# Scaling the residual rows on ScalarE instead of VectorE, in a fused attention and expert layer

## The edit

VectorE no longer writes the scaled rows. It computes `shift = -mean * rstd` for the two row tiles of a unit, one instruction of 128x2. ScalarE writes each row tile of `x2a` as `rstd * res + shift`, one activation each, in the step after the one in which VectorE made the shift, ahead of the other work that it does there behind the exponentials. VectorE's residual addition of the next unit waits until ScalarE has read `res`.

```diff
+        shift = sb("shift", [P, 2, 2], F32)
...
# ScalarE, step s, behind the exponentials and merged_high
+                for what, i in after_step(s - 2):
+                    if what == "WO":
+                        act.wait_ge(shift_done, i + 1)
+                        for t in range(2):
+                            act.activation(x2a[:, 2 * i + t, 0:D], res[:, t, :], ACT.Identity, bias=shift[:, i % 2, t:t + 1],
+                                           scale=rstd[:, t:t + 1]).then_inc(x2_done, 1)
                 for what, i in after_step(s - 1):
...
# VectorE, residual
                     if what == "WO":
+                        if i >= 1:
+                            ve.wait_ge(x2_done, 2 * i)
                         ve.wait_ge(spare_filled, count(what, i))
...
# VectorE, end of the step
                         ve.wait_ge(rstd_done, i + 1)
-                        for t in range(2):
-                            ve.tensor_scalar(x2a[:, 2 * i + t, 0:D], res[:, t, :], mv[:, t, 0:1], rstd[:, t:t + 1],
-                                             ALU.subtract, ALU.mult).then_inc(x2_done, 1)
+                        ve.scalar_tensor_tensor(out=shift[:, i % 2], in0=mv[:, 0:2, 0], scalar=-1.0, in1=rstd[:, 0:2],
+                                                op0=ALU.mult, op1=ALU.mult).then_inc(shift_done, 1)
```

More of the change, by code:

```diff
@@ L278, in layer_kernel @@
         bo_added = sem("bo_added")
-        var_done, rstd_done, x2_done, x2b_done = map(sem, ("var_done", "rstd_done", "x2_done", "x2b_done"))
+        var_done, rstd_done, shift_done, x2_done, x2b_done = map(sem, ("var_done", "rstd_done", "shift_done", "x2_done", "x2b_done"))
         gap_done, egap_done, label_done = map(sem, ("gap_done", "egap_done", "label_done"))
```

## The program it belongs to

```python
x = layernorm(x + attention(x, Wq, bq, Wk, bk, Wv, bv, Wo, bo))   # band of 33 keys, 16 heads of 8
x = layernorm(x + ffn(x, Wg, bg, W1, W2, W3))                     # 8 experts, top 2, capacity 320
def layernorm(x, eps=1e-5):                                       # no gain, no bias
    m, v = mean(x), var(x)                                        # over the 128 columns
    return (x - m) / sqrt(v + eps)
```

## The kernel as it stood

| | |
|---|---|
| Time, median of 3 | 287.31 us (287.05 to 288.36) |
| The profiled execution | 286.11 us, span 284.3 us |
| VectorE (DVE) busy | 203.4 us, 72% |
| TensorE (PE) busy | 176.8 us, 62% |
| GpSimd (POOL) busy | 150.9 us, 53% |
| ScalarE (ACT) busy | 127.6 us, 45% |
| Chain that ended last | DVE 32%, issue 21%, POOL 18%, PE 10%, DMA 8%, ACT 4% |
| of it by line | POOL L548 8%, POOL L500 7%, DVE L755 5%, DVE L877 (`x2a`) 2% |

### Profiler output for the unedited kernel

The page is one execution under the profiler, slowest core; times in us unless marked ns, Lnnn a source line. Parts: engine busy times, 40 slices in busy tenths (PEclk is TensorE's granted clock), DMA queues, the critical chain, the costliest instruction groups (busy, mean ns, idle before and its releaser), DMA issues.

```text
span 284.3 us, 5090 instructions
## 1 busy us (share of the span) xinstructions
PE 176.8 (62%) x1680; PEld 137.4 (48%) x1680; DVE 203.4 (72%) x649; ACT 127.6 (45%) x261; POOL 150.9 (53%) x203
## 2 busy tenths in 40 slices
PE   1348969779795796979665522003399999991000
PEld 1024637457563574757454411003299999980000
DVE  1336498998999989998989864843966777771382
ACT  3225665836465363746333201930146666550034
POOL 8036343633274752578345676889901453347382
PEclk9999577955559575555955555555569999996555
DMA  6368499857002590001000010113001111001744
GB/s 178 123 194 222 149 271 335 259 144 247 0 25 80 132 306 21 3 9 30 11 30 20 19 53 25 39 36 95 0 1 29 52 56 55 24 23 42 213 108 126
DMA packets 30249, 26.90 MB, mean 95 GB/s; under 512 B 2704, under 2 KB 26512, under 8 KB 30096
## 3 DMA queue, kind: packets, MB, share of 16 engines
q1 hardware_dynamic: 26160, 22.09, 26.5%
q0 software_dynamic: 1792, 3.44, 3.7%
q10 hardware_dynamic: 2272, 1.05, 1.3%
HBM read 16.84 MB, written 11.06 MB: 98 GB/s over the span
## 4 chain that ended last, share of the span: by engine, by line
DVE 32%; issue 21%; POOL 18%; PE 10%; DMA 8%; ACT 4%; SPq 3%; ACTq 1%; POOLq 0%; DVEq 0%
POOL returned L548 8%; POOL dispatched L500 7%; DVE oc L755 5%; DVE nmax L836 3%; DVE ret L900 3%; DVE vx_lo L729 2%; SPq L363 2%; DVE qx L736 2%; DMA y<-returned 2%; DVE x2a L877 2%; DVE qk_lo L722 1%; DMA qk_bias<-w_proj 1%; PE s_bank L969 1%; PE s_bank L975 1%; PE t_bank L995 1%
## 5 line engine op out<-in xcount | busy, mean ns | idle before, releaser
L320 POOL TENSOR_TENSOR p_lo<-p,p_hi 128x512 f16<-128x512 f32 x21 | 24.3, 1160 | 30.8 <-ACT p_hi L622 26.5
L548 POOL DMA_INDIRECT returned<-ye,ret x24 | 22.6, 940 | 34.1 <-DVE ye L909 28.9
L621 ACT ACTIVATE p<-t_bank 128x512 f32<-128x512 f32 x32 | 19.0, 592 | 38.3 <-PE t_bank L995 38.2
L755 DVE TENSOR_TENSOR oc<-o_bank,rden 32x64 f32<-32x64 f32 x128 | 28.0, 219 | 1.6
L990 PE MATMUL t_bank<-mT,aux 96*128 96x128 bf16 x128 | 18.2, 291 | 14.3 <-DVE mT L833 14.3
L836 DVE TENSOR_REDUCE nmax<-s_bank 128x8 f32<-128x512 f32 x32 | 21.8, 685 | 5.5 <-PE s_bank L975 5.0
L665 ACT ACTIVATE gate<-s_bank 128x320 f32<-128x320 f32 x32 | 14.0, 437 | 23.2 <-PE t_bank L1129 23.2
L919 DVE TENSOR_TENSOR h<-gate,t_bank 128x320 f32<-128x320 f32 x32 | 15.4, 483 | 12.6 <-ACT gate L665 12.6
L465 POOL TENSOR_SCALAR qx<-q,f32c 96x512 f16<-96x512 f16 x24 | 16.8, 707 | 12.7 <-DMA q<-qk_parts 12.5
L969 PE MATMUL s_bank<-half 32*128 32x512 bf16 x32 | 16.8, 525 | 9.7 <-DMA k<-qk_parts 7.6
L1012 PE MATMUL o_bank<-vx_hi,p_hi 128*128 128x66 f16 x128 | 21.5, 232 | 1.4 <-DVE p_lo L320 1.1
(11 more groups left out here) (153 smaller groups left out, 607.8 us busy)
## 6 DMA issues: line engine op xcount, KB each, us to landing
w_raw<-W SPq DMA_DIRECT2D x24, 256.0 KB, 5.3
qk_parts<-qk_hi SPq DMA_DIRECT2D x8, 256.0 KB, 2.2
returned<-zero SPq DMA_DIRECT2D x1, 2048.0 KB, 13.8
y<-returned SPq DMA_DIRECT2D x8, 256.0 KB, 4.5
q<-qk_parts SPq DMA_DIRECT2D x12, 128.0 KB, 2.8
k<-qk_parts SPq DMA_DIRECT2D x12, 128.0 KB, 2.9
dispatched<-c_disp SPq DMA_DIRECT2D x1, 1300.0 KB, 7.7
xe<-dispatched SPq DMA_DIRECT2D x8, 130.0 KB, 2.2
```

Source lines behind the costliest of these rows:

```text
L320: engine.tensor_tensor(p_lo[:, n % 2, :], p32[:, n % 2, :], p_hi[:, n % 2, :], ALU.subtract).then_inc(p_lo_done[n % 2], 1)
L548: gp.indirect_dma_start(back, bass.IndirectOffsetOnAxis(ap=ret[0:n, e % 4, j:j + 1], axis=0), ye[0:n, e % 2, j, :], None).then_inc(returne ...
L755: ins = ve.tensor_tensor(oc[lanes, u % 2, first:second + 1:second - first], num, rden[lanes, n % 2].unsqueeze(3).to_broadcast([QB, 2, NG, ...
```

## Measured

The edit saved 1.5% of the run time.

| | before | after |
|---|---|---|
| Time, median of 4 | 287.84 us (287.05 to 288.81) | 283.47 us (283.19 to 284.71) |
| The profiled execution | 286.11 us, span 284.3 us | 283.19 us, span 281.4 us |

The ratio is 0.9852, with a 95% interval of 0.9824 to 0.9881. By the ratio that is 4.3 us less, between 3.4 and 5.1. The prediction was made when three runs of the kernel before stood at 287.31 us; a fourth has moved that median.

The account below looks back on a forecast made before the run. VectorE was taken to bound the kernel until about 146 us, GpSimd and its sends the tail. Savings of 2.7 + 0.8 = 3.5 us, with little taken off for other waits, gave 284.0 us, range 282.6 to 286.2.

Parts of the forecast that it names:

- front: Units 0 to 5, until about 146 us: VectorE bounds the kernel and saves 0.4 to 0.5 us a unit, about 2.7 us.
- tail: Units 6 and 7: a shorter VectorE piece brings slots and GpSimd's sends some 0.4 us forward each, 0.8 us in all.
- The term that was mis-sized: In each unit on VectorE: one 128x2 instruction replaces the scaling pair, counted at 0.2 us with its link.
- VectorE's wait for the reciprocal root: In the tail: VectorE waits for the reciprocal root before the pair, and computes the slots only after the pair.
- ScalarE's room: Behind the exponentials after the residual: two activations, about 0.9 us a unit, fit into 2.93 us idle and delay no exponential.
- the prediction's way to a slower kernel: ScalarE, held by the shift, delays exponentials; each unit loses about 0.5 us, giving 291 us; slower by over 0.5%: chance 0.06.
- Later rows: Rows come roughly 0.7 us later, but the transposes there run some microseconds behind.
- that margin: Last group: rows are 0.6 us later, but its label and slots had over 1 us in hand against the sends.
- the rest did move along: Behind the sends in the tail: everything there moves along with the earlier sends; no separate size given.

## Review

### Why the prediction was right

The prediction was 284.0 us, from 3.5 us saved: 2.7 in a front, where VectorE bounds the kernel (units 0 to 5, until about 146 us), and 0.8 in a tail, where GpSimd's sends bound it (units 6 and 7). Measured were 283.47 us: 4.3 us less by the timed runs (3.4 to 5.1). The two traces show 3.3 us less from a maximum that VectorE computes at about 54 us, before unit 0's pair, to the first send of the last group. The mechanism held in both parts. That the time came out within about half a microsecond is partly luck: the front was put 0.5 us too high, the tail 0.3 too low, and the timed runs hold another microsecond that the traces do not show.

**The main cause** is that VectorE, which bounds the kernel until about 146 us and releases the sends behind it, has a shorter piece in every unit: the two instructions that scaled the rows, 0.60 to 0.74 us, became one of 0.16 to 0.42 us that makes only the shift. This is shown by a run in which VectorE computed the old pair in addition, into rows that nobody reads, with everything else as changed: 288.47 us, 5.0 us more than the changed kernel and slower than the kernel before. Who writes the rows does not matter, only whose time it takes.

**The front (2.7 us predicted).** The right mechanism, a little too large. From that maximum to the first send behind units 0 to 5 the traces show 2.2 us. With the pairs of units 6 and 7 alone put back on VectorE the kernel took 284.87 us and kept all of those 2.2 us.

**The term that was mis-sized** is the shift, counted at 0.2 us in every unit. It took 0.16 us in units 0, 2 and 5 and 0.40 to 0.42 in units 1, 3 and 4. VectorE and GpSimd in the timeline of the changed kernel, at units 1 and 3, then VectorE alone at unit 5:

```profile
71.91 0.69 POOL L466 TENSOR_SCALAR qx<-q,f32c 96x512 f16<-96x512 f16 x1
72.21 0.40 DVE L885 SCALAR_TENSOR_TENSOR shift<-mv,rstd 128x2 f32<-128x2 f32 x1
...
107.69 0.68 POOL L466 TENSOR_SCALAR qx<-q,f32c 96x512 f16<-96x512 f16 x1
107.97 0.42 DVE L885 SCALAR_TENSOR_TENSOR shift<-mv,rstd 128x2 f32<-128x2 f32 x1
...
139.87 0.16 DVE L885 SCALAR_TENSOR_TENSOR shift<-mv,rstd 128x2 f32<-128x2 f32 x1
```

In units 1, 3 and 4 GpSimd is in the middle of an expansion of the queries (`qx`), and the shift ends within 0.02 us of it: at 72.61 beside 72.60, at 108.39 beside 108.37. In the others GpSimd has none running. The old pair paid there too, 0.72 to 0.74 us against 0.60, but less. In the kernel before, at unit 1:

```profile
72.06 0.69 POOL L465 TENSOR_SCALAR qx<-q,f32c 96x512 f16<-96x512 f16 x1
72.36 0.72 DVE L877 TENSOR_SCALAR x2a<-res,mv,rstd 128x128 f32<-128x128 f32 x2
```

So those units save 0.32 us and the others 0.44, and 3 x 0.32 + 3 x 0.44 is 2.3 us. In the chain, from the maximum of one unit to that of the next (for unit 5 to the first send behind it), the stretches of units 1, 3 and 4 became 0.28 to 0.30 us shorter and those of units 0, 2 and 5 0.43 to 0.44, in all 2.2 us. The Trainium skill (SBUF — State Buffer, Who interferes with whom) says that a VectorE instruction with two SBUF inputs contends with a GpSimd instruction that reads SBUF, for a port pair that is an exclusive lock, and that the order of issue decides who is blocked; these rows agree, with the shift's end within 0.02 us of GpSimd's. In the run with the old pair added behind the shift, the shift of unit 3 took 0.42 us and the pair behind it 0.59: there the instruction that came first during GpSimd's paid, and the pair behind it did not. A run without the expansion at that place was not made, so that much is read from traces alone.

**The tail (0.8 us predicted).** The right mechanism. VectorE's wait for the reciprocal root ahead of the piece, for which the prediction names rows that do not hold it, is in the trace: 4.40 us ahead of unit 7's. GpSimd's waits for the slots fell from 0.95 to 0.49 us and, a unit later, from 0.82 to 0.40, because VectorE computes the slots right behind the shorter piece; together that is 0.88 us. From the first send behind unit 5 to the first of the last group the traces show 1.1 us. With the pairs of units 6 and 7 put back the waits were 0.95 and 0.82 us again, and 0.17 us of the 1.1 stayed. With the pairs of units 0 to 5 put back and only units 6 and 7 changed, this stretch saved 0.96 us, and the kernel 0.6 us (0.2 to 1.1).

**ScalarE's room.** The prediction let the activations fit into ScalarE's idle time behind the exponentials. Right. The two took 0.88 us together, as counted (0.9), and the next exponential in unit 5 waited 2.71 us for TensorE all the same. The Trainium skill (ScalarE: Activation LUTs, What ACT_TABLE_LOAD costs) gives 186 ns plus 0.833 ns a column and 93 ns for each operand that is a pointer. By it an activation of 128 columns with scale and bias would be 479 ns, an estimate, and the trace has 487. With ScalarE's pair done twice the kernel took 283.64 us, 0.2 us from the changed kernel and within the spread. So the prediction's way to a slower kernel, exponentials delayed by 0.5 us a unit (291 us), is far off: even twice the work does not do it.

**Later rows.** The prediction let the rows come 0.7 us later at no cost. Right. In unit 5 they are ready 1.4 us behind the normalisation of the attention output (`oc`) instead of 0.6, and TensorE does not wait for them. Behind unit 7 VectorE's copy of the transposed rows now waits 0.64 us, which it did not before. In the last group the slots came 1.9 us before GpSimd turned to them, against 2.7 before: that margin was spent in part, not used up. And the rest did move along. Behind the sends GpSimd splits expert weights, and a small copy on VectorE (8.8 us long both times) ends only with these; the first return of rows came at 215.36 us, where it had been at 218.66.

**What is left open** is the last microsecond between 3.3 us in the traces and 4.3 us timed. The profiled execution of the kernel before (286.11 us) is below all 20 timed runs of it beside the experiments (286.63 to 288.31, median 287.53), so the pair of traces probably understates the gain. Against the median of those 20 the changed kernel is 4.1 us faster. The rest was not traced to a line.

### What to carry to other kernels

Ask which engine a piece of work delays, not how long the piece is: here 0.88 us on an engine that waits for a bank anyway replaced 0.60 to 0.74 us on the engine that bounds this stretch, and the kernel gained. An instruction that releases another engine's send is worth shortening even where its own engine is mostly idle: VectorE waits 4.40 us ahead of unit 7's piece, before and after, and shortening that piece still brought the slots forward. When a new VectorE instruction is sized from a row of the same shape, look also at what GpSimd does at that moment: 0.16 us alone was 0.42 beside its expansion.

### What the runs showed of the hardware

The same instructions, ahead of any changed one, took 0.7 us more in some executions. From the last `nmax` step at about 41 us to the maximum at about 54 us it was 12.92 to 12.93 us in four of the six traces, before, after and the four experiments (40.59 to 53.51 in the kernel before) and 13.63 us in two: with the pairs of units 0 to 5 put back (40.69 to 54.32), and with the old pair added on VectorE. The granted TensorE clock differs there, and the difference goes with it in all six. By stretch, the kernel before and then the run with the pairs of units 0 to 5 put back (the columns are the stretch, its length, the busy us of PE, PEld, DVE, ACT and POOL with counts, granted clock, DMA share, GB/s):

```profile
41.00:46.00 5.00, 4.63 (x50) 3.58 (x51) 4.46 (x16) 2.40 (x6) 0.45 (x2) 0.50 1.05 316
46.00:51.00 5.00, 4.61 (x73) 3.19 (x70) 4.18 (x11) 3.73 (x8) 3.64 (x4) 0.93 1.04 315
```

```profile
41.00:46.00 5.00, 4.53 (x48) 3.49 (x49) 4.56 (x16) 2.40 (x6) 0.45 (x2) 0.50 1.00 302
46.00:51.00 5.00, 5.00 (x47) 3.37 (x45) 3.56 (x10) 3.07 (x7) 3.45 (x3) 0.50 1.11 353
```

All six traces show 0.50 (1.2 GHz) from 41 to 46 us, with TensorE busy for 4.1 to 4.8 of 5 us. From 46 to 51 us the four were granted 0.89 to 0.95, so 2.4 GHz for most of it, and the two stayed at 0.50. They had parted earlier: from 36 to 41 us the four had been granted 0.84 to 0.92 and the two 0.50; what set that off is open. So a difference of 0.7 us between single executions of this kernel need not come from its code, and stretches between landmarks compare better than spans.
